# Decay and mix kept in PSUM, xs made before the accumulation, and D*x moved from ScalarE to GpSimd, in a fused Mamba-style layer

## The chip, the cores and the metric

One core of one Trainium2 chip runs the whole program. The metric is the device time of one execution in microseconds (us), as the median of several runs; smaller is better.

## The reference, cut to what matters

The input x has 2 sequences of 512 tokens with 512 channels. The first half of the layer normalises x and projects it to a gate, to x, B and C of a state-space model (128 heads of 64 channels in 8 groups, 128 states) and to one step size dt per head. x, B and C go through a causal convolution of 4 taps and a SiLU. Then, for each head, over chunks of tokens:

```
xs      = x * dt;   cum = cumsum(A * dt)
Y_diag  = ((C B^T) * exp(cum_i - cum_j), lower triangle) @ xs
states  = carried over chunks:  B^T (exp(cum_end - cum) * xs), decayed by exp(cum_end)
Y_off   = exp(cum) * (C @ states)
y       = (Y_diag + Y_off + D * x) * silu(gate)
out     = (y * rsqrt(mean over the group of y^2 + eps) * norm_w) @ out_proj.T
```

The result is normalised and added to x. The second half is a linear layer of 512 by 512 with a rank-8 correction from the two best of 28 experts; it too is normalised and added. Everything is fp32. The kernel reaches that with products of a high and a low part (hi*hi + hi*lo + lo*hi), so most operands exist twice.

## The kernel before, in words

Each engine has its own instruction list, written out by hand; engines meet only through semaphores. For each of the 2 sequences there is an opening, then 8 groups, then a closing part with the experts. Seven groups run in a hardware loop (`run_groups`), the eighth is written out apart (`last`). A group has 16 heads, taken as two halves of 8 heads, and each half goes through 4 chunks of 128 tokens: 8 **steps** s = 0 to 7, with h = s // 4 and chunk c = s % 4. While a step runs, the engines also prepare what later steps need: the projections ("tiles") of the next group's x, B and C with their convolution, the gate's projection, and the hi and lo parts of weights.

What each engine does in a step s, in its own order:

- TensorE (PE): the state product into `ps_s` (L687), the 24 products of `mix` with `xs` into `ps_y` (L695), `open_step(s+1)` (the exponents cum_i - cum_j of 8 heads into `ps_diff`, L635, and the transposed x into `ps_x`, L642), the gate's product, the turning of y (L726), the product with the carried state (L649), D*x turned into `ps_y` (L662), the tile products, and the output product. All long products go through one helper, so their lines are L504 to L506; they are told apart by their operands: wg is the gate, tile the projections, wo the output.
- ScalarE (ACT): `make_decay` for step s+1 (L935, exp of `ps_diff` into `decay`), `hi_xs` (L941), the gate's SiLU (L830), `yt_hi` (L1003), the square of y (L1008), parts of `wg_hi` in steps 2 and 6 (L801), `hi_mix` (L945, the bf16 high part of `mix`), then **`make_dx`** (L842, D*x for one block of 128 channels), the scale and bias of the convolution (`scale_conv`, L820), in steps 3 and 7 the scaling of `load_raw` (L807), the high part of the next tile (`hi_tile`, L793) and the SiLU of the convolution (L826). Exp and SiLU each bring a table load.
- VectorE (DVE): `make_xs` for step s+1 (L1345), `make_mix` (L1352, `mix` = min(`decay`, 1) * `gram`), `yt_lo` (L1410), `sum_out` (L1262, adds a finished output to `acc`), `lo_mix` (L1358), `y_off` (L1432), the three taps of each convolution (L1225), then `open_step` (state L1373 or L1376, `y_sum` L1382 or L1384) and `close_step` (takes the output product out of PSUM). In step 7 a second `sum_out` follows `close_step`.
- GpSimd (POOL): y = `y_sum` * gate (L1130), `lo_tile` (L1070), in steps 0 and 4 half of `wo_lo` (L1137), `make_xd` (L1106), `lo_xs` (L1112), in steps 2 and 6 `lo_load` (the low part of the next gate weights, L1078, four instructions), in steps 4 to 7 the small `rstd` (L1151), and `state_dec` (L1158).
- SyncE issues the DMAs; it waits for semaphores of the same kind.

`make_dx` runs 8 times in each of the first seven groups (by `ready_dx`: one block in steps 0, 2, 4 and 5, two blocks in steps 1 and 6), and 4 times in the last group and in each opening. `ps_diff` takes two of the eight PSUM banks; `decay` and `mix` are fp32 buffers of 128x1024 in SBUF, and they also serve at other times as `fin` and `hg` of the closing part.

Of the kernel before, what the change touches and what calls it, by code (L numbers as in the profile page):

```python
# [12 lines left out]
P = 128  # L13
# [77 lines left out]
def layer_kernel(nc, x_in, w_xbc, w_dt, w_gate, w_out, w_base, w_routed, w_lora_b, params,  # L91
                 dt_bias, a_log, ident_in, tri_in, rows_rhs_in, rows_lhs_in, expert_ids, out):
    cum_dram = nc.dram_tensor("cum_rows", [HEADS, CUM_ROWS, SEQ], BF16, kind="Internal").ap()
    with ExitStack() as ctx:
        def sb(name, shape, dt=F32):
            return ctx.enter_context(nc.sbuf_tensor(name, shape, dt))
# [35 lines left out]
        decay = sb("decay", [P, HALF_HEADS, P])  # L132
        mix = sb("mix", [P, HALF_HEADS, P])
# [55 lines left out]
        hg = mix[:, :, :].rearrange("p h i -> p (h i)")[:, 0:CHUNKS * LORA].rearrange("p (c n) -> p c n", c=CHUNKS)  # L189
        hg_t = hg_turn[0:LP, :, :].rearrange("p a (c t i) -> p (a c) t i", c=2, t=LT)  # L190
        fin = decay[:, :, :].rearrange("p (c a) i -> p c (a i)", c=2)
# [169 lines left out]
        def _(sp):  # L361
            sp.dma_start(part[:, :, :], x_in[0].rearrange("(c p) n -> p c n", p=P)).then_inc(x_loaded, 16)
            for dst, src in ((ident[:, :], ident_in), (tri[:, :], tri_in), (ids[:, :], expert_ids),
                             (lora_b[:, :, :], w_lora_b), (bias[:, :], dt_bias),
                             (alog_b[:, :], a_log.to_broadcast([P, HEADS])),
                             (decay[:, :, :].rearrange("p h i -> p (h i)"), rows_rhs_in),
                             (mix[:, 0, :], rows_lhs_in)):
                sp.dma_start(dst, src).then_inc(consts_in, 16)
# [130 lines left out]
        def _(pe):  # L499
# [88 lines left out]
            for b in range(BATCH):  # L588
# [38 lines left out]
                def open_step(g, s):  # L627

                    h, c = (s // CHUNKS) % 2, s % CHUNKS

                    pe.wait_ge(rows_in[s % 2], g * (32 * STEPS // 2) + 32 * (b * GROUPS * STEPS // 2 + s // 2 + 1))

                    pe.wait_ge(decay_done, done(b, g, s, 1))
                    for q in range(2):
                        last = nc.tensor.matmul(ps_diff[:, 4 * q:4 * q + 4, :].rearrange("p h i -> p (h i)"),  # L635
                                                rows_lhs[:, s % 2, :], rows_rhs[:, s % 2, 512 * q:512 * (q + 1)],
                                                start=True, stop=True)
                    last.then_inc(diff_done, 1)
# [149 lines left out]
        def _(act):  # L788
# [66 lines left out]
            for b in range(BATCH):  # L855
# [74 lines left out]
                def make_decay(g, s):  # L930


                    act.wait_ge(diff_done, done(b, g, s))
                    act.wait_ge(mix_done, done(b, g, s, 1))
                    nc.scalar.activation(decay[:, :, :], ps_diff[:, :, :], ACT.Exp).then_inc(decay_done, 1)  # L935
# [7 lines left out]
                def hi_mix(g, s):  # L943
                    act.wait_ge(mix_done, done(b, g, s))
                    nc.scalar.activation(mix_hi[:, :, :], mix[:, :, :], ACT.Copy).then_inc(mix_hi_done, 1)  # L945
# [7 lines left out]

                for t in range(HT):
                    make_dx(0, t, first_no(b, FIRST_TILES.index(("x0", t))) - b, 2)

                def ready_dx(g, s, last):

                    if s == 0:
                        return [(1, 0, first_no(b, HALF_0_TILES) - b if isinstance(g, int) and g == 0 else  # L960
                                 tile_no(b, g - 1, 6, 0, False) - b, 1)]
                    if s == 1:
                        return [(1, 1, tile_no(b, g - 1, 7, 0, False) - b, 1),
                                (1, 2, tile_no(b, g, 0, 0, last) - b, 1)]
                    if s == 2:
                        return [(1, 3, tile_no(b, g, 1, 0, last) - b, 1)]
                    if last or s < CHUNKS:
                        return []
                    return {4: [(0, 0, tile_no(b, g, 3, 1, last) - b, 2)], 5: [(0, 1, tile_no(b, g, 4, 0, last) - b, 2)],
                            6: [(0, 2, tile_no(b, g, 5, 0, last) - b, 2), (0, 3, tile_no(b, g, 5, 1, last) - b, 2)],  # L970
                            7: []}[s]
# [11 lines left out]
                def body(g, last):  # L983
                    steps = LAST_TILE_STEPS if last else TILE_STEPS
                    for s in range(STEPS):
# [37 lines left out]
                        for h_dx, t, made, which in ready_dx(g, s, last):  # L1023
                            make_dx(h_dx, t, made, which)
# [33 lines left out]
        def _(pool):  # L1058
# [23 lines left out]
            pool.sem_inc(y_done, CREDIT)  # L1082
            nc.gpsimd.memset(minus_half[:, :], -0.5)
# [9 lines left out]
            for b in range(BATCH):  # L1093
# [26 lines left out]
                def body(g, last):  # L1120
                    steps = LAST_TILE_STEPS if last else TILE_STEPS
                    for s in range(STEPS):
# [53 lines left out]
        def _(dve):  # L1176
# [106 lines left out]
            for slot in range(2):  # L1283
                nc.vector.tensor_copy(rows_rhs[:, slot, :], decay[:, :, :].rearrange("p h i -> p (h i)"))
                nc.vector.tensor_copy(rows_lhs[:, slot, :], mix[:, 0, :])
# [4 lines left out]
            for b in range(BATCH):  # L1290
# [57 lines left out]
                def make_mix(g, s):  # L1348

                    c = s % CHUNKS  # L1350
                    dve.wait_ge(decay_done, done(b, g, s))
                    nc.vector.scalar_tensor_tensor(out=mix[:, :, :], in0=decay[:, :, :], scalar=1.0,  # L1352
                                                   in1=gram[:, c:c + 1, :].to_broadcast([P, HALF_HEADS, P]),
                                                   op0=ALU.min, op1=ALU.mult).then_inc(mix_done, 1)

                def lo_mix(g, s):
                    dve.wait_ge(mix_hi_done, done(b, g, s))
                    nc.vector.tensor_tensor(mix_lo[:, :, :], mix[:, :, :], mix_hi[:, :, :],  # L1358
                                            ALU.subtract).then_inc(mix_lo_done, 1)
# [231 lines left out]
```

## Time and profile before

| | us |
|---|---|
| runs (3) | 1929.86, 1929.9, 1931.36; median 1929.9 |
| the profiled execution | 1931.11 |
| its span, first to last instruction | 1929.0 |

The profile describes one execution, whose span is 1929.0 us; the 2.1 us beside it lie before the first and after the last instruction. Busy time is a union for each engine. TensorE's matmuls overlap (one starts before the one ahead of it has left the array), so its start times say more than its durations. A wait in square brackets is idle time of that engine just before the instruction, with the instruction whose end released it.

### The profile page before, as it was taken

How to read it: one execution, taken by the hardware profiler on the slowest of the kernel's cores; microseconds unless marked ns; L12 is line 12 of the kernel's file. 1: busy time of each engine (PE TensorE's matmuls, PEld its weight loads, DVE VectorE, ACT ScalarE, POOL GpSimd, SP SyncE). 2: the span in 40 equal slices, each digit the busy share in tenths (PEclk: the TensorE clock that was granted, in tenths of full speed). 3: DMA queues.
4: the chain of work that ended last, by engine and by line, in shares of the span. 5: the costliest groups of instructions: out<-in, count | busy, mean ns of one | idle time of the engine just before them, and what ended most of it. 6: DMA issues, size and time to landing. Idle time of an engine off the chain costs nothing.

```text
span 1929.0 us, 33232 instructions
## 1 busy us (share of the span) xinstructions
PE 1782.9 (92%) x10792; PEld 1361.2 (71%) x10792; DVE 1439.4 (75%) x1945; ACT 1512.7 (78%) x2278; POOL 1134.7 (59%) x840
## 2 busy tenths in 40 slices
PE   5799999999999999998678999999999999999876
PEld 3677777777777777776556777777777777777654
DVE  5678778787878777776677787877777777877665
ACT  3888888888888888887258888888888888888851
POOL 3366666566666667565334665666656676666551
PEclk9899999999999999999789999999999999999997
DMA  4112121212212112111221211221112221211110
GB/s 137 60 51 73 67 72 39 77 65 74 67 44 78 66 66 64 52 50 46 94 77 55 79 64 48 72 72 66 48 68 67 72 67 45 94 50 66 45 55 22
DMA packets 48827, 124.15 MB, mean 64 GB/s; under 512 B 15136, under 2 KB 15648, under 8 KB 40336
## 3 DMA queue, kind: packets, MB, share of 16 engines
q1 hardware_dynamic: 48784, 123.60, 19.2%
q8 instruction: 24, 0.39, 0.1%
q14 instruction: 19, 0.16, 0.0%
HBM read 120.39 MB, written 2.88 MB: 64 GB/s over the span
## 4 chain that ended last, share of the span: by engine, by line
ACT 31%; DVE 25%; issue 20%; PE 17%; DMA 3%; POOL 2%; DVEq 1%; ACTq 1%; SPq 1%; POOLq 0%
DVE conv L1225 13%; ACT L935 5%; ACT L830 5%; ACT mix_hi L945 4%; PE ring L504 3%; ACT decay L935 3%; PE ring L505 3%; PE ring L506 3%; DVE mix L1352 3%; ACT yt_hi L1003 2%; ACT y_sq L1008 2%; ACT wg_hi L801 2%; DMA load_raw<-w_out 2%; ACT xs_hi L941 2%; ACT conv L820 1%
## 5 line engine op out<-in xcount | busy, mean ns | idle before, releaser
L1225 DVE SCALAR_TENSOR_TENSOR conv<-ring,par,conv 128x511 f32<-128x511 f32 (+2 forms) x480 | 355.9, 746 | 53.6 <-ACT conv L820 42.1
L1130 POOL TENSOR_TENSOR y<-y_sum,gate 128x512 f32<-128x512 f32 x128 | 167.5, 1309 | 298.2 <-DVE y_sum L1382 276.2
L1070 POOL TENSOR_TENSOR tile_lo<-tile_raw,tile_hi 128x512 fp32r<-128x512 f32 x162 | 235.4, 1461 | 178.5 <-ACT tile_hi L793 178.5
L1352 DVE SCALAR_TENSOR_TENSOR mix<-decay,gram 128x1024 f32<-128x1024 f32 x128 | 227.7, 1779 | 83.9 <-ACT decay L935 83.6
L504 PE MATMUL ring<-xn_hi,tile_hi 128*128 128x512 f32 x648 | 268.0, 414 | 5.5 <-DVE decay L1204 2.2
L1358 DVE TENSOR_TENSOR mix_lo<-mix,mix_hi 128x1024 bf16<-128x1024 f32 x128 | 198.0, 1547 | 85.6 <-ACT mix_hi L945 85.4
L506 PE MATMUL ring<-xn_hi,tile_lo 128*128 128x512 f32 x648 | 255.6, 394 | 0.0
L505 PE MATMUL ring<-xn_lo,tile_hi 128*128 128x512 f32 x648 | 255.2, 394 | 0.0
L504 PE MATMUL ring<-wo_hi,yt_hi 128*128 128x512 f32 x512 | 208.7, 408 | 31.9 <-DVE yt_lo L1410 31.8
L504 PE MATMUL ring<-wg_hi,xn_hi 128*128 128x512 f32 x536 | 221.5, 413 | 13.9 <-POOL wg_lo L1078 13.9
L1078 POOL TENSOR_TENSOR wg_lo<-load_raw,wg_hi 128x512 fp32r<-128x512 f32 x136 | 192.4, 1436 | 47.0 <-ACT wg_hi L801 47.0
L1410 DVE TENSOR_TENSOR yt_lo<-ps_x,yt_hi 128x512 fp32r<-128x512 f32 x128 | 88.3, 690 | 174.1 <-ACT yt_hi L1003 174.1
L826 ACT ACTIVATE x_cm<-conv 128x512 f32<-128x512 f32 x128 | 80.7, 631 | 170.1 <-DVE conv L1225 169.1
L506 PE MATMUL ring<-wg_hi,xn_lo 128*128 128x512 f32 x536 | 210.6, 393 | 0.0
L505 PE MATMUL ring<-wg_lo,xn_hi 128*128 128x512 f32 x536 | 210.1, 392 | 0.0
L505 PE MATMUL ring<-wo_lo,yt_hi 128*128 128x512 f32 x512 | 203.6, 398 | 0.0
L506 PE MATMUL ring<-wo_hi,yt_lo 128*128 128x512 f32 x512 | 203.5, 397 | 0.0
L1112 POOL TENSOR_TENSOR xs_lo<-xs,xs_hi 128x512 bf16<-128x512 f32 x128 | 185.8, 1452 | 7.7 <-ACT xs_hi L941 7.7
L830 ACT ACT_TABLE_LOAD x128 | 164.2, 1283 | 2.3
L935 ACT ACT_TABLE_LOAD x128 | 164.2, 1283 | 2.3
L1106 POOL TENSOR_TENSOR xd<-xs,end_dec 128x512 f32<-128x512 f32 x96 | 145.2, 1513 | 14.0 <-DVE xs L1345 14.0
L504 PEld LDWEIGHTS ring<-wo_hi,yt_hi 128*128 128x128 f32 x512 | 96.8, 189 | 71.2 <-issue 29.2
(180 smaller groups left out, 4557.8 us busy)
## 6 DMA issues: line engine op xcount, KB each, us to landing
tile_raw<-w_xbc SPq DMA_DIRECT2D x160, 256.0 KB, 2.6
load_raw<-w_gate SPq DMA_DIRECT2D x32, 1024.0 KB, 4.9
load_raw<-w_out SPq DMA_DIRECT2D x32, 1024.0 KB, 4.8
part<-x_in SPq DMA_DIRECT2D x2, 1024.0 KB, 6.1
rows_rhs<-cum_rows SPq DMA_DIRECT2D x128, 6.0 KB
rows_lhs<-cum_rows SPq DMA_DIRECT2D x128, 6.0 KB
load_raw<-w_base SPq DMA_DIRECT2D x2, 1024.0 KB, 5.4
x_cm<-x_in SPq DMA_DIRECT2D x2, 1024.0 KB, 5.1
```

The lines of the kernel that those rows point to most:

```text
L504: nc.tensor.matmul(dst, lh, rh, start=(k == 0), stop=False)
L505: nc.tensor.matmul(dst, lh, rl, start=False, stop=False)
L506: last = nc.tensor.matmul(dst, ll, rh, start=False, stop=(k == n - 1 and not group))
L830: nc.scalar.activation(gate[:, slot, :], ring[:, bank, :], ACT.Silu).then_inc(gate_done, 1)
L935: nc.scalar.activation(decay[:, :, :], ps_diff[:, :, :], ACT.Exp).then_inc(decay_done, 1)
L1070: nc.gpsimd.tensor_tensor(tile_lo[:, slot, :], tile_raw[:, slot, :], f(tile_hi[:, slot, :]), ALU.subtract).then_inc(tile_lo_done, 1)
L1078: last = nc.gpsimd.tensor_tensor(dst[:, k, 0:width], src, f(hi[:, k, 0:width]), ALU.subtract)
L1112: nc.gpsimd.tensor_tensor(xs_lo[:, :], xs[:, :], xs_hi[:, :], ALU.subtract).then_inc(xs_lo_done, 1)
L1130: nc.gpsimd.tensor_tensor(y[:, :], y_sum[:, :], gate[:, s % 2, :], ALU.mult).then_inc(y_done, 1)
L1225: ins = nc.vector.scalar_tensor_tensor(out=total[:, d:SEQ], in0=ring[:, bank, 0:SEQ - d], scalar=par[:, o + 3 - d:o + 4 - d], in1=total[:, ...
L1352: nc.vector.scalar_tensor_tensor(out=mix[:, :, :], in0=decay[:, :, :], scalar=1.0, in1=gram[:, c:c + 1, :].to_broadcast([P, HALF_HEADS, P] ...
L1358: nc.vector.tensor_tensor(mix_lo[:, :, :], mix[:, :, :], mix_hi[:, :, :], ALU.subtract).then_inc(mix_lo_done, 1)
```

## The change

`decay` and `mix` lose their SBUF buffers. The exponential is written back over `ps_diff`, `make_mix` reads it there and writes its result there, and `hi_mix` and `lo_mix` read it there. `ps_diff` is now in use until `lo_mix` has read it, so PE's `open_step` waits for `mix_lo_done` of the step before in place of `decay_done`; `make_decay` no longer waits for the `mix` before it. The buffers `fin` and `hg` get memory of their own.

`make_xs` of step s+2 is now called at the end of DVE's step s, right after `close_step`; before, it was the first call of DVE's step s+1. Nothing stands between these two places except in step 7, where the second `sum_out` does: there `make_xs` now comes ahead of that `sum_out` and no longer behind it.

`make_dx` leaves ScalarE's list. GpSimd makes D*x as a tensor_tensor with the factor of each channel repeated along the tokens, near the end of its step: after `lo_load` and `rstd`, ahead of the tile at the end of steps 3 and 7 and of `state_dec`. The four blocks of an opening are made by GpSimd before its first `make_xd`.

```
-        decay = sb("decay", [P, HALF_HEADS, P])
-        mix = sb("mix", [P, HALF_HEADS, P])
+        fin = sb("fin", [P, 2, HID])
+        hg_all = sb("hg_all", [P, CHUNKS, LORA])
...
-                    pe.wait_ge(decay_done, done(b, g, s, 1))
+                    pe.wait_ge(mix_lo_done, done(b, g, s, 1))
...
-                    act.wait_ge(mix_done, done(b, g, s, 1))
-                    nc.scalar.activation(decay[:, :, :], ps_diff[:, :, :], ACT.Exp).then_inc(decay_done, 1)
+                    nc.scalar.activation(ps_diff[:, :, :], ps_diff[:, :, :], ACT.Exp).then_inc(decay_done, 1)
...
-                    nc.scalar.activation(mix_hi[:, :, :], mix[:, :, :], ACT.Copy).then_inc(mix_hi_done, 1)
+                    nc.scalar.activation(mix_hi[:, :, :], ps_diff[:, :, :], ACT.Copy).then_inc(mix_hi_done, 1)
...
-            def make_dx(h, t, made, which):
-                act.wait_ge(conv_done, made)
-                o = PAR_D + which * HT + t
-                nc.scalar.activation(dx[:, h, t, :], x_cm[:, h, t, :], ACT.Copy,
-                                     scale=par[:, o:o + 1]).then_inc(dx_done, 1)
...
+            def make_dx(h, t, made, which):
+                pool.wait_ge(conv_done, made)
+                o = PAR_D + which * HT + t
+                nc.gpsimd.tensor_tensor(dx[:, h, t, :], x_cm[:, h, t, :], par[:, o:o + 1].to_broadcast([P, SEQ]),
+                                        ALU.mult).then_inc(dx_done, 1)
...
# GpSimd, body of a step, after lo_load and rstd
+                        if s == 0:
+                            pool.wait_ge(par_done, par_no(b, g))
+                        for h_dx, t, made, which in ready_dx(g, s, last):
+                            make_dx(h_dx, t, made, which)
                         if c == CHUNKS - 1 and next_tiles(s, last):
...
# VectorE
-                    nc.vector.scalar_tensor_tensor(out=mix[:, :, :], in0=decay[:, :, :], scalar=1.0,
+                    nc.vector.scalar_tensor_tensor(out=ps_diff[:, :, :], in0=ps_diff[:, :, :], scalar=1.0,
                                                    in1=gram[:, c:c + 1, :].to_broadcast([P, HALF_HEADS, P]),
...
-                    nc.vector.tensor_tensor(mix_lo[:, :, :], mix[:, :, :], mix_hi[:, :, :],
+                    nc.vector.tensor_tensor(mix_lo[:, :, :], ps_diff[:, :, :], mix_hi[:, :, :],
...
                 open_step(0, 0)
+                make_xs(0, 1)
...
-                        if not is_last(last, s):
-                            make_xs(g, s + 1)
...
                         close_step(g, s, last)
+                        if not (last and s >= STEPS - 2):
+                            make_xs(g, s + 2)
                         if s == STEPS - 1:
                             sum_out(c, drained(b, g, ("out", s), last), bg_no(b, g, c))
```

## Rows read from the trace of the kernel before

**Rows 1.** Window of one group: length, busy PE, PEld, DVE, ACT, POOL; clock, DMA.
```profile
1339.14:1446.62 107.48, 105.03 (x658) 80.54 (x655) 83.52 (x107) 91.50 (x139) 68.99 (x51) 1.00 0.19 65
```

**Rows 2.** Waits of PE: waiter, releaser, us in total, times, longest.
```profile
PE ring L504 <- DVE yt_lo L1410: 31.8, 43, 1.7
...
PE ring L504 <- POOL wg_lo L1078: 13.9, 30, 1.8
```

**Rows 3.** Timeline of PE around one turn of the loop; start, us, instruction.
```profile
1447.06 0.60 PE L642 MATMUL ps_x<-ident,x_cm 128*128 128x128 f32 x4
1447.95 0.49 PE L504 MATMUL ring<-wg_hi,xn_hi 128*128 128x512 f32 x1 [0.29 <-POOL wg_lo L1078]
...
1452.13 0.49 PE L504 MATMUL ring<-xn_hi,tile_hi 128*128 128x512 f32 x1
...
1455.50 0.50 PE L504 MATMUL ring<-wo_hi,yt_hi 128*128 128x512 f32 x1 [0.34 <-DVE yt_lo L1410]
...
1460.38 0.60 PE L642 MATMUL ps_x<-ident,x_cm 128*128 128x128 f32 x4
1460.74 0.48 PE L504 MATMUL ring<-wg_hi,xn_hi 128*128 128x512 f32 x1
...
1464.08 0.66 PE L726 MATMUL ps_x<-ident,y 128*128 128x128 f32 x4 [0.36 <-DVE xs L1345]
...
1469.77 0.49 PE L504 MATMUL ring<-wo_hi,yt_hi 128*128 128x512 f32 x1 [0.97 <-DVE yt_lo L1410]
...
1499.99 0.50 PE L504 MATMUL ring<-wg_hi,xn_hi 128*128 128x512 f32 x1 [0.42 <-POOL wg_lo L1078]
```

**Rows 4.** Groups by line and shape: busy, mean ns; idle before.
```profile
L1352 DVE SCALAR_TENSOR_TENSOR mix<-decay,gram 128x1024 f32<-128x1024 f32 x128 | 227.7, 1779 | 83.9 <-ACT decay L935 83.6
...
L1358 DVE TENSOR_TENSOR mix_lo<-mix,mix_hi 128x1024 bf16<-128x1024 f32 x128 | 198.0, 1547 | 85.6 <-ACT mix_hi L945 85.4
...
L1410 DVE TENSOR_TENSOR yt_lo<-ps_x,yt_hi 128x512 fp32r<-128x512 f32 x128 | 88.3, 690 | 174.1 <-ACT yt_hi L1003 174.1
...
L1137 POOL TENSOR_TENSOR wo_lo<-load_raw,wo_hi 128x1024 fp32r<-128x1024 f32 x32 | 85.6, 2676 | 69.4 <-ACT wo_hi L813 69.4
```

**Rows 5.** Timeline of DVE, steps 4 to 0.
```profile
1419.50 0.68 DVE L1376 TENSOR_TENSOR state<-ps_s,state_dec 128x512 f32<-128x512 f32 x1
...
1446.48 2.32 DVE L1225 SCALAR_TENSOR_TENSOR conv<-ring,par,conv 128x511 f32<-128x511 f32 x3 [1.38 <-ACT conv L820]
...
1461.90 1.52 DVE L1262 SCALAR_TENSOR_TENSOR acc<-out_tmp,rstd,acc 128x512 f32<-128x512 f32 x1
...
1465.51 3.42 DVE L1352 SCALAR_TENSOR_TENSOR mix<-decay,gram 128x1024 f32<-128x1024 f32 x1
```

**Rows 6.** Timeline of POOL, steps 4 to 7.
```profile
1417.14 1.04 POOL L1158 TENSOR_TENSOR state_dec<-state,chunk_dec 128x512 f32<-128x512 f32 x1
...
1443.60 4.22 POOL L1078 TENSOR_TENSOR wg_lo<-load_raw,wg_hi 128x512 fp32r<-128x512 f32 x3 [0.50 <-ACT wg_hi L801]
1447.77 0.54 POOL L1151 TENSOR_TENSOR rstd<-var,minus_half 128x1 f32<-128x1 f32 x1
1449.47 1.29 POOL L1130 TENSOR_TENSOR y<-y_sum,gate 128x512 f32<-128x512 f32 x1 [1.16 <-DVE y_sum L1382]
1450.72 1.28 POOL L1070 TENSOR_TENSOR tile_lo<-tile_raw,tile_hi 128x512 fp32r<-128x512 f32 x1
1451.95 2.03 POOL L1106 TENSOR_TENSOR xd<-xs,end_dec 128x512 f32<-128x512 f32 x1
...
1495.38 4.55 POOL L1078 TENSOR_TENSOR wg_lo<-load_raw,wg_hi 128x512 fp32r<-128x512 f32 x3 [0.17 <-ACT wg_hi L801]
```

**Rows 7.** Timeline of ACT, end of step 6 to step 0.
```profile
1444.45 1.33 ACT L842 ACTIVATE dx<-x_cm,par 128x512 f32<-128x512 f32 x2
...
1456.52 0.79 ACT L820 ACTIVATE conv<-ring,par 128x512 f32<-128x512 f32 x1
...
1467.34 0.59 ACT L1003 ACTIVATE yt_hi<-ps_x 128x512 fp32r<-128x512 f32 x1
```

More of the change, by code:

```diff
@@ L188, in layer_kernel @@
         routed = ps_diff[:, :, :].rearrange("p (c a) i -> p c (a i)", a=ROUTED // P)
-        hg = mix[:, :, :].rearrange("p h i -> p (h i)")[:, 0:CHUNKS * LORA].rearrange("p (c n) -> p c n", c=CHUNKS)
+        hg = hg_all
         hg_t = hg_turn[0:LP, :, :].rearrange("p a (c t i) -> p (a c) t i", c=2, t=LT)
-        fin = decay[:, :, :].rearrange("p (c a) i -> p c (a i)", c=2)
         consts_in, consts_done = sem("consts_in"), sem("consts_done")
@@ L365, in _ @@
                              (alog_b[:, :], a_log.to_broadcast([P, HEADS])),
-                             (decay[:, :, :].rearrange("p h i -> p (h i)"), rows_rhs_in),
-                             (mix[:, 0, :], rows_lhs_in)):
+                             (fin[:, :, :].rearrange("p c n -> p (c n)"), rows_rhs_in),
+                             (hg_all[:, 0, 0:P], rows_lhs_in)):
                 sp.dma_start(dst, src).then_inc(consts_in, 16)
@@ L952, in hi_next @@
                         hi_tile(slot, g * (16 * TILES_G // 2) + 16 * (n0 // 2 + 1))
[L954 to L971, printed above, removed]
                 make_decay(0, 0)
@@ L1022, in body @@
                             act.wait_ge(par_done, par_no(b, g))
-                        for h_dx, t, made, which in ready_dx(g, s, last):
-                            make_dx(h_dx, t, made, which)
                         for i, tile in enumerate(steps[s]):
@@ L1112, in lo_xs, with ready_dx @@
                     nc.gpsimd.tensor_tensor(xs_lo[:, :], xs[:, :], xs_hi[:, :], ALU.subtract).then_inc(xs_lo_done, 1)
+                pool.wait_ge(par_done, par_no(b, -1))
+                for t in range(HT):
+                    make_dx(0, t, first_no(b, FIRST_TILES.index(("x0", t))) - b, 2)
+                def ready_dx(g, s, last):
+                    if s == 0:
+                        return [(1, 0, first_no(b, HALF_0_TILES) - b if isinstance(g, int) and g == 0 else
+                                 tile_no(b, g - 1, 6, 0, False) - b, 1)]
+                    if s == 1:
+                        return [(1, 1, tile_no(b, g - 1, 7, 0, False) - b, 1),
+                                (1, 2, tile_no(b, g, 0, 0, last) - b, 1)]
+                    if s == 2:
+                        return [(1, 3, tile_no(b, g, 1, 0, last) - b, 1)]
+                    if last or s < CHUNKS:
+                        return []
+                    return {4: [(0, 0, tile_no(b, g, 3, 1, last) - b, 2)], 5: [(0, 1, tile_no(b, g, 4, 0, last) - b, 2)],
+                            6: [(0, 2, tile_no(b, g, 5, 0, last) - b, 2), (0, 3, tile_no(b, g, 5, 1, last) - b, 2)],
+                            7: []}[s]
                 pool.wait_ge(cum_exps, 2 * b + 2)
@@ L1152, in body @@
                                                     ALU.pow).then_inc(rstd_done, 1)
+                        if s == 0:
+                            pool.wait_ge(par_done, par_no(b, g))
+                        for h_dx, t, made, which in ready_dx(g, s, last):
+                            make_dx(h_dx, t, made, which)
                         if c == CHUNKS - 1 and next_tiles(s, last):
@@ L1283, in _ @@
             for slot in range(2):
-                nc.vector.tensor_copy(rows_rhs[:, slot, :], decay[:, :, :].rearrange("p h i -> p (h i)"))
-                nc.vector.tensor_copy(rows_lhs[:, slot, :], mix[:, 0, :])
+                nc.vector.tensor_copy(rows_rhs[:, slot, :], fin[:, :, :].rearrange("p c n -> p (c n)"))
+                nc.vector.tensor_copy(rows_lhs[:, slot, :], hg_all[:, 0, 0:P])
             nc.vector.tensor_copy(mix_lo[:, 0, 0:1], ident[:, 0:1])
```

## The prediction

> **What bounds the kernel now.** I read the window of one group in the loop first: of 107.48 us TensorE is busy for 105.03, ScalarE for 91.50, VectorE for 83.52, GpSimd for 68.99, and TensorE runs at its 2.4 GHz level (granted clock 1.00) [rows 1]. So inside the loop the work of ScalarE and VectorE is mostly covered by TensorE, and taking busy time off them buys nothing in itself. What can be had is the 2.45 us that TensorE stands still in each group, and the next view, TensorE's own timeline, says where that is: five places, with 0.29, 0.34, 0.36, 0.97 and 0.42 us of idle time, 2.38 in all [rows 3].
>
> The idle time is not the whole price of a stop. Where the gate's product follows the turned x without a wait, it starts 0.36 us after it (1460.38 to 1460.74); where it waits for wg_lo it starts 0.89 us after it (1447.06 to 1447.95) [rows 3]. That is 0.53 later, with 0.29 shown as idle, because the busy bar of the instruction before hides the rest. I count 0.2 us on top of each stop: 2.38 + 5 x 0.2 = 3.4 us a group. 14 groups run in the loop (7 for each sequence), so about 47 us of stops are there. The list of TensorE's waits agrees on who is to blame: yt_lo from VectorE 31.8 us, wg_lo from GpSimd 13.9 us [rows 2].
>
> **Decay and mix in PSUM.** No transfer or instruction goes away. The longest group of VectorE, the mix, takes 1779 ns on average and mix_lo 1547 [rows 4], but these are means over two kinds. Mix and mix_lo have two inputs in SBUF. Where GpSimd works beside them, both sides stretch: the mix at 1465.51 takes 3.42 us, xd on GpSimd 2.03, three parts of wg_lo 4.55 [rows 5, 6]. Where the other operand comes from PSUM the time is steady: yt_lo 690 ns in the mean of 128, three taps of a convolution 2.32 [rows 4, 5]. From yt_lo, 512 elements in 0.69, I put 1024 elements of the new form at 2 x 0.69 = 1.38 at the most, and by the best I see the stretch is gone: 1.3 us each. VectorE then gains (1.78 - 1.3 + 1.55 - 1.3) x 128 = 93 us of busy time, and GpSimd loses its stretch where it met these two. No row shows VectorE or ScalarE writing to PSUM; from below I bound that at 1.3, from above by the worst mix, 3.42, and take 1.3, as the inputs are of the form of yt_lo. Even at 3.42 step 0 would only be where it is, since its mix takes that now [rows 5]. ScalarE's exp and copy keep their length.
>
> The price of the new wait in open_step is nothing: TensorE has waited for the same mix_lo before the 24 products that stand ahead of it. The dropped wait of the exp is worth nothing, as that mix was long past.
>
> What it buys on the path is wg_lo. In step 2 the last three parts start at 1495.38 and take 4.55; at the 1.29 us of an undisturbed GpSimd subtraction of that shape (tile_lo 1.28, y 1.29) they take 3.8 to 3.9, and end at 1499.2 instead of 1499.93 [rows 6]. TensorE's stop at 1499.99, 0.42 + 0.2 = 0.62, goes. In step 6 three parts take 4.22 and become 3.85, and mix_lo and xs_lo ahead no longer collide; the stop at 1447.95, 0.49, goes [rows 3, 6].
>
> **xs ahead of the accumulation.** At 1461.90 VectorE adds to acc for 1.52 us, and xs, behind it, holds up TensorE at 1464.08 for 0.36 + 0.2 = 0.5 us [rows 3, 5]. With xs in front this stop goes. The addition now stands before the parameters and the mix of step 0, where the exp is late anyway. This edit is one instruction in eight steps.
>
> **D*x on GpSimd.** ScalarE drops 8 instructions of 0.66 us a group (1.33 for two [rows 7]). The two of step 6 count: VectorE waited 1.38 us for the convolution behind them (1446.48) [rows 5], so the taps, the SiLU and the exp of step 7 move up by 1.2 us, and yt_lo of step 7 is no longer late: 0.34 + 0.2 = 0.5 us less.
>
> On GpSimd two blocks now stand between rstd (ends 1448.31) and y of step 7 (1449.47) [rows 6]. Price of one: GpSimd's product with a factor repeated along the row, state_dec, takes 1.04 alone, xd 2.03 in collision [rows 6]. These are my bounds; I take 1.05, since the partners of collision have moved to PSUM. With wg_lo 0.8 us earlier (0.4 from its own parts; the other 0.4 is an estimate, half of what the shorter mix_lo and mix give VectorE a step sooner), rstd ends at 1447.5, the blocks at 1449.6, y at 1450.9 and tile_lo at 1452.2, against 1452.0 now. TensorE began that product at 1452.13 and without its stop for wg_lo could at 1451.6 [rows 3], so this is a new stop of about 0.6 us. Step 7 pays it in each group. Elsewhere GpSimd has room: state_dec of step 4 would move from 1418.18 to 1419.2, and VectorE takes it at 1419.50 [rows 5, 6]. GpSimd's added 133 us (128 x 1.04) are about what it gets back from the collisions.
>
> The Trainium skill speaks against this edit: "GPSIMD Engine Reference", section "Engine selection", keeps elementwise work of two inputs off GpSimd, as about twice as slow as VectorE. Its 4497 ns for 2048 elements give an estimate of 1.12 us for 512, and by it the new stop would be 0.15 us longer, 2 us over the run; the trace's 1.04 is below it.
>
> **Step 0, the largest stop.** From the convolution of step 7 (1456.52) to yt_hi of step 0 (1467.34) ScalarE runs 10.8 us without a pause [rows 7]; yt_hi, yt_lo and the signals take 1.5 more, so 12.3 from that convolution to the output product (the 1.5 from the 0.59 and 0.69 of the two [rows 4, 7] and an estimated 0.2 for signals). It starts late now because ScalarE was late; afterwards it starts when the tile product of step 7 is done: 1452.2 and the 2.8 that it lasts (1452.13 to 1455.50, less 0.34 + 0.2 [rows 3]) make 1455.0, and 0.2 for the signal. yt_lo is then ready at 1455.2 + 12.3 = 1467.5. TensorE itself needs from the output product of step 7 to that of step 0 14.27 us today (1455.50 to 1469.77), less 0.56 and 1.17 of stops, 12.5 [rows 3]; from 1455.0 that is 1467.5 too. So the stop of 0.97 + 0.2 goes, but with nothing to spare, and the mix of 3.42 that now stands before yt_lo must be short.
>
> **The sum.** Around step 7 to step 0 TensorE arrives at 1467.5 against 1469.77: 2.2 us, which I round down to 2.0. With 0.6 from step 3 it is 2.6 us a group, 14 x 2.6 = 36 us. In the two last groups, where waits for wg_lo of 13.9 - 14 x (0.29 + 0.42) = 4.0 us are left over from the loop [rows 2, 3], I take half, 2 us. The opening gives nothing: GpSimd has its four blocks done while it waits for xs. 1931.1 (the profiled execution: span 1929.0 and 2.1 around it) less 38 is 1893; the median of the runs is 1.2 below that execution, so I say 1892 us.
>
> **Rivals.** (A) ScalarE's chain stays: step 0 is held by 12.3 us of ScalarE whatever goes before, and the boundary gives back nothing. Against it stands that this chain starts with a convolution that waits for ScalarE itself. Left are 0.6 x 14 + 2 = 10 us: 1920. (B) Slower: GpSimd becomes the bound in step 7. Each 0.1 us more for a block of D*x moves the tile product of step 7 by 0.2. At 2.03 the gain of 2.6 falls to 0.6; from 2.35 on it is a loss. The farthest row is wo_lo with twice the elements, 2676 ns [rows 4]; at that price the group loses 0.65, and the time is 1931 + 9 - 2 = 1938. For it speaks that the chain wg_lo, rstd, two blocks, y, tile_lo has no slack; against it that 1.04 is seen for the same form. (C) All stops go, the new one too, and the last groups gain as well: 14 x 3.4 + 8 = 55 us, 1875. (D) The change does nothing: the freed engines were covered, and the moved stops take the place of the old, 1930.
>
> **Chances.** Forecast (gain of 25 to 48 us) 0.62; A (4 to 25) 0.20; C 0.06; D 0.04; B 0.08. A measurement of this kernel tells 0.2%, 4 us, from no change. Faster by more 0.88, within it 0.04, slower 0.08. The range runs from C's edge, 1876, to just short of A's end, 1917; by these chances it holds 8 in 10. The forecast alone is 1882 to 1905.
>
> **What would show it.** Right: mix and mix_lo in one narrow group near 1.3 us each; xd, xs_lo and wg_lo on GpSimd at 1.04 to 1.3; no wait of TensorE for xs, hardly one for wg_lo; in step 7 a short new wait for y or tile_lo; D*x on GpSimd at 1.05. Wrong: yt_lo of step 0 still late by about 1 us (A); D*x above 2 us with tile_lo as TensorE's largest wait (B); mix above 2 us in PSUM, or stretched as before, by which the reason with the two inputs falls.

## The result, and the profile after

The changed kernel takes 1871.0 us in the median of 4 runs (1868.7 to 1872.4) against 1930.2 us: a ratio of 0.9691 with a 95% interval of 0.9674 to 0.9708. Faster, as forecast, but by 59 us where 38 were expected, and 5 us below the range. The profiled execution has a span of 1869.1 us (before: 1929.0), 59.9 less.

The window of one group in the loop (start and end, length, then busy PE, PEld, DVE, ACT, POOL, the clock, DMA), the answer to [rows 1]:

```profile
1300.71:1404.40 103.69, 103.14 (x645) 80.91 (x652) 76.30 (x107) 86.57 (x130) 66.90 (x59) 1.00 0.20 67
```

A group is 3.79 us shorter, and TensorE stands still for 0.55 us in place of 2.45 (0.4 of the 0.55 is only shown: 8 of the 16 records of `ps_diff` in the group are missing from this trace; in another run of the same kernel, where none is missing, a group has 0.13). So about 2.3 us of the 3.8 were idle time; the other 1.5 came out of TensorE's "busy" time, where the tail of the matmul before a stop covers part of the stop. GpSimd is no busier, 66.90 against 68.99 us, although it now makes D*x.

TensorE's waits (waiter, releaser, us in total, times, longest), as in [rows 2]:

```profile
PE ring L504 <- DVE yt_lo L1412: 12.7, 15, 1.7
...
PE ps_x L726 <- POOL y L1129: 7.5, 4, 2.1
...
PE ring L504 <- POOL wg_lo L1049: 2.0, 2, 1.0
...
PE ring L504 <- POOL tile_lo L1041: 1.0, 2, 0.5
```

yt_lo was late 43 times and wg_lo 30 times; now 15 and 2, and by TensorE's timeline all of these lie in the first and the last group of a sequence (12 of the 15, and both for wg_lo, in the last). The wait for y is no new one: it was 7.5 us in 4 times before, too. TensorE's timeline around the turn of the loop, to be laid beside [rows 3] (start, duration, instruction):

```profile
1404.62 0.60 PE L642 MATMUL ps_x<-ident,x_cm 128*128 128x128 f32 x4
1404.97 0.47 PE L504 MATMUL ring<-wg_hi,xn_hi 128*128 128x512 f32 x1
...
1408.16 0.60 PE L726 MATMUL ps_x<-ident,y 128*128 128x128 f32 x4
...
1409.33 0.50 PE L504 MATMUL ring<-xn_hi,tile_hi 128*128 128x512 f32 x1
...
1412.17 0.40 PE L504 MATMUL ring<-wo_hi,yt_hi 128*128 128x512 f32 x1
...
1416.95 0.60 PE L642 MATMUL ps_x<-ident,x_cm 128*128 128x128 f32 x4
1417.31 0.48 PE L504 MATMUL ring<-wg_hi,xn_hi 128*128 128x512 f32 x1
...
1424.74 0.50 PE L504 MATMUL ring<-wo_hi,yt_hi 128*128 128x512 f32 x1
```

No row has a wait in brackets. From the turned x of step 7 to the output product of step 0 it was 22.71 us (1447.06 to 1469.77 [rows 3]) and is 20.12 (1404.62 to 1424.74). The groups of VectorE and GpSimd by line and shape (busy, mean ns, idle before), as in [rows 4]:

```profile
L1355 DVE SCALAR_TENSOR_TENSOR ps_diff<-ps_diff,gram 128x1024 f32<-128x1024 f32 x128 | 157.3, 1229 | 54.1 <-ACT ps_diff L927 53.8
L1361 DVE TENSOR_TENSOR mix_lo<-ps_diff,mix_hi 128x1024 bf16<-128x1024 f32 x128 | 156.5, 1223 | 84.5 <-ACT mix_hi L937 84.3
...
L1049 POOL TENSOR_TENSOR wg_lo<-load_raw,wg_hi 128x512 fp32r<-128x512 f32 x136 | 174.6, 1308 | 62.3 <-ACT wg_hi L801 60.1
...
L1059 POOL TENSOR_TENSOR dx<-x_cm,par 128x512 f32<-128x512 f32 x128 | 131.9, 1043 | 0.0
L1085 POOL TENSOR_TENSOR xd<-xs,end_dec 128x512 f32<-128x512 f32 x96 | 100.4, 1046 | 6.1 <-DVE xs L1348 6.1
```

The mix fell from 1779 to 1229 ns, mix_lo from 1547 to 1223. D*x costs GpSimd 1.04 us a block, and all 96 of xd now take that. GpSimd's timeline in steps 6 and 7, as in [rows 6]:

```profile
1400.41 3.81 POOL L1049 TENSOR_TENSOR wg_lo<-load_raw,wg_hi 128x512 fp32r<-128x512 f32 x3 [0.46 <-ACT wg_hi L801]
1404.18 0.54 POOL L1150 TENSOR_TENSOR rstd<-var,minus_half 128x1 f32<-128x1 f32 x1
1404.68 2.04 POOL L1059 TENSOR_TENSOR dx<-x_cm,par 128x512 f32<-128x512 f32 x2
1406.67 1.30 POOL L1129 TENSOR_TENSOR y<-y_sum,gate 128x512 f32<-128x512 f32 x1
1407.93 1.27 POOL L1041 TENSOR_TENSOR tile_lo<-tile_raw,tile_hi 128x512 fp32r<-128x512 f32 x1
1409.16 1.04 POOL L1085 TENSOR_TENSOR xd<-xs,end_dec 128x512 f32<-128x512 f32 x1
```

wg_lo ends at 1404.22, 0.40 us before the turned x of that step; before, 0.76 after it (1443.60 + 4.22 against 1447.06 [rows 3, 6]). The two blocks, y and tile_lo follow without a gap, tile_lo ends at 1409.20, and the tile product starts at 1409.33. ScalarE's chain of step 0, as in [rows 7]:

```profile
1412.37 0.78 ACT L820 ACTIVATE conv<-ring,par 128x512 f32<-128x512 f32 x1 [0.17 <-PE ring L506]
...
1423.19 0.59 ACT L976 ACTIVATE yt_hi<-ps_x 128x512 fp32r<-128x512 f32 x1
```

It is still 10.82 us from the convolution to yt_hi, without a pause. But it now begins by waiting for TensorE. The page's chain of work that ended last says the same in shares: TensorE 44% (before 17%), ScalarE 11% (31%), VectorE 10% (25%), and GpSimd 15% (2%), of which D*x is 2: GpSimd's list is now in part on the path.

To see where the time went I use one measure for all kernels below: the time from the start of the exponents (`ps_diff`, L635) in one of TensorE's steps to that in its next, as the median over 12 groups of the loop (all but the first of each sequence). Steps 1, 2, 5 and 6 are the same within 0.05 us in all kernels. The last column is the median of the runs. The kernel before was run again beside the experiments, and the ratios below are to these runs: 1931.65 us beside the first four, 1930.39 beside the next four, 1930.23 beside the last two.

| us | step 7 | step 0 | step 3 | step 4 | group | run |
|---|---|---|---|---|---|---|
| before | 13.35 | 14.49 | 15.00 | 13.02 | 107.44 | 1930 |
| after | 12.34 | 12.68 | 14.33 | 12.80 | 103.69 | 1871.0 |
| PSUM alone | 12.59 | 13.37 | 14.32 | 13.14 | 104.96 | 1893.0 |
| xs order alone | 13.35 | 14.06 | 15.03 | 13.01 | 107.00 | 1925.8 |
| D*x alone | 14.50 | 13.90 | 15.04 | 13.29 | 108.27 | 1941.4 |
| PSUM and D*x | 12.37 | 12.68 | 14.32 | 12.80 | 103.73 | 1870.7 |
| PSUM and xs order | 12.60 | 13.36 | 14.32 | 13.09 | 104.90 | 1890.6 |
| changed, D*x early | 11.97 | 12.76 | 14.32 | 12.80 | 103.41 | 1866.1 |
| changed, a block more | 13.33 | 12.68 | 14.33 | 12.80 | 104.69 | 1884.1 |
| changed, mix in SBUF | 12.81 | 12.68 | 14.82 | 13.24 | 105.13 | 1893.2 |
| changed, decay in SBUF | 13.32 | 12.67 | 14.32 | 12.80 | 104.66 | 1888.0 |

### The profile page after: what moved, and what is told of

Read it like the earlier page. It is cut to its first block, busy times and chain, and to the rows that moved or that the text cites. A ratio compares the mean times of both kernels' runs of the same rounds, so it can differ in the third digit from the quotient of the medians.

```text
span 1869.1 us, 33020 instructions
## 1 busy us (share of the span) xinstructions
PE 1753.2 (94%) x10664; PEld 1365.3 (73%) x10792; DVE 1332.0 (71%) x1945; ACT 1433.8 (77%) x2150; POOL 1106.4 (59%) x968
## 4 chain that ended last, share of the span: by engine, by line
PE 44%; issue 15%; POOL 15%; ACT 11%; DVE 10%; DMA 3%; SPq 1%; POOLq 0%; DVEq 0%; ACTq 0%
PE ring L504 10%; PE ring L506 10%; PE ring L505 10%; POOL wg_lo L1049 5%; POOL tile_lo L1041 4%; DVE conv L1228 3%; PE ps_s L687 3%; DMA load_raw<-w_out 2%; PE ps_y L695 2%; PE ps_s L649 2%; POOL xs_lo L1091 2%; POOL dx L1059 2%; ACT L830 1%; ACT wo_hi L813 1%; PE ps_x L642 1%
## 5 line engine op out<-in xcount | busy, mean ns | idle before, releaser
L1041 POOL TENSOR_TENSOR tile_lo<-tile_raw,tile_hi 128x512 fp32r<-128x512 f32 x162 | 206.8, 1284 | 202.0 <-ACT tile_hi L793 202.0
L1361 DVE TENSOR_TENSOR mix_lo<-ps_diff,mix_hi 128x1024 bf16<-128x1024 f32 x128 | 156.5, 1223 | 84.5 <-ACT mix_hi L937 84.3
L1049 POOL TENSOR_TENSOR wg_lo<-load_raw,wg_hi 128x512 fp32r<-128x512 f32 x136 | 174.6, 1308 | 62.3 <-ACT wg_hi L801 60.1
L1355 DVE SCALAR_TENSOR_TENSOR ps_diff<-ps_diff,gram 128x1024 f32<-128x1024 f32 x128 | 157.3, 1229 | 54.1 <-ACT ps_diff L927 53.8
L820 ACT ACTIVATE conv<-ring,par 128x512 f32<-128x512 f32 x160 | 124.9, 781 | 55.8 <-PE ring L506 55.8
L1091 POOL TENSOR_TENSOR xs_lo<-xs,xs_hi 128x512 bf16<-128x512 f32 x128 | 149.4, 1167 | 2.3 <-ACT xs_hi L933 2.3
L504 PEld LDWEIGHTS ring<-xn_hi,tile_hi 128*128 128x128 f32 x648 | 123.5, 191 | 33.9 <-issue 5.0
```

Of the source, the lines that this page charges most:

```text
L504: nc.tensor.matmul(dst, lh, rh, start=(k == 0), stop=False)
L1041: nc.gpsimd.tensor_tensor(tile_lo[:, slot, :], tile_raw[:, slot, :], f(tile_hi[:, slot, :]), ALU.subtract).then_inc(tile_lo_done, 1)
L1049: last = nc.gpsimd.tensor_tensor(dst[:, k, 0:width], src, f(hi[:, k, 0:width]), ALU.subtract)
L1355: nc.vector.scalar_tensor_tensor(out=ps_diff[:, :, :], in0=ps_diff[:, :, :], scalar=1.0, in1=gram[:, c:c + 1, :].to_broadcast([P, HALF_HEA ...
L1361: nc.vector.tensor_tensor(mix_lo[:, :, :], ps_diff[:, :, :], mix_hi[:, :, :], ALU.subtract).then_inc(mix_lo_done, 1)
```

## The experiments

My theory (theory 1 in the expectations): PSUM takes the second SBUF input from the mix and mix_lo and so ends their collisions with GpSimd; with that done, D*x off ScalarE frees the chain of convolution, exp and yt_hi, and its place on GpSimd costs a short stop in step 7. Against it stand the rivals of the prediction, and for the collisions, that it is the output in PSUM that makes those instructions short.

**PSUM alone.**

```
-  nc.scalar.activation(decay[:, :, :], ps_diff[:, :, :], ACT.Exp)
+  nc.scalar.activation(ps_diff[:, :, :], ps_diff[:, :, :], ACT.Exp)
-  scalar_tensor_tensor(out=mix, in0=decay, in1=gram ...)      # mix_hi, mix_lo read mix
+  scalar_tensor_tensor(out=ps_diff, in0=ps_diff, in1=gram ...) # and read ps_diff
```

> Only decay and mix move to PSUM; D*x stays on ScalarE, xs behind the accumulation. Theory 1 (the collisions between VectorE and GpSimd were the larger part of what the change removes): both stops for wg_lo go, xd, xs_lo and wg_lo on GpSimd drop to 1.04 to 1.3 us, and the stop of step 0 shrinks; about 2 us a group and 4 in the last groups, so near 1898 us. Theory 2 (ScalarE's D*x was the larger part, as ScalarE's chain sets the late yt_lo): only the two stops for wg_lo go, 1.1 us a group, near 1914 us.

1893.0 us, ratio 0.9801 (0.9783 to 0.9819): theory 1, and 5 us more than it gave. Step 3 has its whole gain from this part, and step 0 gets 1.12 of its 1.81 us. The mix, not ScalarE, was the last to hold yt_lo there. In the trace before, ScalarE's yt_hi of step 0 is done at 1467.93 (1467.34 + 0.59 [rows 7]), but VectorE's yt_lo starts only where the mix of 3.42 ends (1465.51 + 3.42 = 1468.93 [rows 5]):

```profile
1468.86 0.68 DVE L1410 TENSOR_TENSOR yt_lo<-ps_x,yt_hi 128x512 fp32r<-128x512 f32 x1
```

With the mix at 1.23 us, and D*x still on ScalarE, TensorE no longer waits for yt_lo in step 0 of these groups. The stop for wg_lo is gone from the loop, too; what stays is yt_lo, mostly in step 7 and in the last groups, and xs:

```profile
PE ring L503 <- DVE yt_lo L1408: 21.7, 32, 1.6
...
PE ps_x L725 <- DVE xs L1343: 5.0, 14, 0.4
```

**xs order alone.**

```
+  if not (last and s >= STEPS - 2): make_xs(g, s + 2)   # after close_step, ahead of sum_out
-  if not is_last(last, s): make_xs(g, s + 1)            # first in the next step
```

> Only the order of xs and the second accumulation changes. Both theories: the stop of TensorE for xs in step 0 (0.5 us a group) goes, but the same step stops again for yt_lo, which hangs on ScalarE and on the mix of 3.42 us and does not move; so the gain is passed on and lost, 1927 to 1931 us. If the 0.5 us counts by itself: 1923 us.

1925.8 us, ratio 0.9971 (0.9961 to 0.9982): 5.8 us less, outside the 1927 to 1931 that I expected. Step 0 gets 0.43 us shorter, which times 14 is 6.0. I had taken it that the mix of 3.42 us in step 0 stays; it does not (VectorE, then GpSimd):

```profile
1675.04 1.22 DVE L1352 SCALAR_TENSOR_TENSOR mix<-decay,gram 128x1024 f32<-128x1024 f32 x1
```

```profile
1675.19 3.32 POOL L1137 TENSOR_TENSOR wo_lo<-load_raw,wo_hi 128x1024 fp32r<-128x1024 f32 x1 [2.19 <-ACT wo_hi L813]
```

Now the mix starts 0.15 us ahead of wo_lo on GpSimd; it takes 1.22 us, and wo_lo 3.32. Before, it started 0.42 us behind wo_lo and took 3.42, and wo_lo 2.76. So TensorE's wait for yt_lo fell (31.8 to 27.5 us) in place of growing, but TensorE's wait for y_off, which stands behind a mix_lo of 2.12 us, rose from 1.6 us and took back about half of what step 0 had won (TensorE is 0.88 us ahead at the output product, 0.43 at the end):

```profile
PE ps_s L687 <- DVE y_off L1431: 6.9, 18, 0.6
```

**D*x alone.**

```
-  nc.scalar.activation(dx[:, h, t, :], x_cm[:, h, t, :], ACT.Copy, scale=par[:, o:o + 1])
+  nc.gpsimd.tensor_tensor(dx[:, h, t, :], x_cm[:, h, t, :], par[:, o:o + 1].to_broadcast([P, SEQ]), ALU.mult)
```

> Only D*x moves to GpSimd. Theory 1: GpSimd still collides with mix and mix_lo, so wg_lo is as late as before and two blocks of D*x of 1.04 to 2 us come behind it, so that y and tile_lo of step 7 become late; against that ScalarE is earlier by 1.3 us. Near 1925 us, 1915 to 1940. Theory 2: the gain of ScalarE carries over, near 1895 us.

1941.4 us, ratio 1.0054 (1.0032 to 1.0075): slower by 0.5%, and just above the 1915 to 1940 that I expected. The groups of both engines show why:

```profile
L1355 DVE SCALAR_TENSOR_TENSOR mix<-decay,gram 128x1024 f32<-128x1024 f32 x128 | 252.2, 1971 | 79.2 <-ACT decay L928 79.2
...
L1059 POOL TENSOR_TENSOR dx<-x_cm,par 128x512 f32<-128x512 f32 x128 | 165.2, 1303 | 0.0
```

More work on GpSimd meets the same two instructions of VectorE: the mix goes from 1779 to 1971 ns, and D*x takes 1303 in place of 1043. Two of TensorE's waits have grown (before: tile_lo 1.8 us in 3 times, y 7.5 in 4):

```profile
PE ring L504 <- POOL tile_lo L1042: 16.6, 16, 1.1
...
PE ps_x L726 <- POOL y L1129: 13.2, 20, 2.1
```

This is rival B, in its place (step 7 grows by 1.15 us). Step 0 still gains 0.59.

**PSUM and D*x, xs order as before.** The two edits above together.

> The whole change without the new place of xs. Theory 1: the accumulation ahead of xs collides less, but holds xs back by 0.7 us; the stop of step 0 for xs stays in part, 0.2 to 0.5 us a group, so 1874 to 1878 us. If xs costs nothing once the rest is done: 1871 us.

1870.7 us, ratio 0.9693 (0.9674 to 0.9712): all of the gain. The order of xs is worth nothing here: with ScalarE rid of D*x, the addition to acc starts 1.09 us after the turned x of step 0, where it was 1.48 in PSUM alone and 1.52 before [rows 3, 5], and xs behind it is in time. And the parts don't add: against the 1931.65 us beside them, -38.7 and +9.7 us make -29, together they give -61.

**The changed kernel again,** with no edit, as the measure for the next three.

> The changed kernel itself once more, beside the next three on one chip, so that differences of 0.2% can be told. Both theories: 1871 us within 2, a ratio of 0.969 to the kernel before, and 0.33 us of a stop of TensorE in front of step 7's tile product in each group.

1872.6 us (1868.9 to 1872.9), ratio 0.9694 (0.9681 to 0.9708).

**D*x early.** The call moves from behind rstd to in front of the subtraction for wg_lo.

```
+  for h_dx, t, made, which in ready_dx(g, s, last): make_dx(h_dx, t, made, which)
   if s == CHUNKS - 2: lo_load(wg_lo, wg_hi, gate_no(b, g, 1))
   if s == STEPS - 2 and not last: lo_load(wg_lo, wg_hi, gate_no(b, g + 1, 0))
   ...                                                   # rstd
-  for h_dx, t, made, which in ready_dx(g, s, last): make_dx(h_dx, t, made, which)
```

> The changed kernel with D*x moved ahead of the subtraction that makes wg_lo, instead of behind rstd. In step 6 GpSimd stands 1.75 us for wg_hi just there. Theory 1 (the last stop in the loop is the two blocks in front of y and tile_lo of step 7, rival B's place at a small price): the blocks go into that pause, y and tile_lo of step 7 come about 1.5 us earlier, the 0.33 us goes, 14 x 0.33 = 4.6 us: 1866 us. Rival (the blocks end 0.3 us into wg_lo's turn and wg_lo has no slack): the stop for wg_lo comes back with as much, 1871 us.

1866.1 us (1865.0 to 1870.4), ratio 0.9675 (0.9662 to 0.9688); the intervals of the two ratios still overlap; what tells the two apart is step 7 in their traces. GpSimd in steps 6 and 7:

```profile
1391.54 1.17 POOL L1089 TENSOR_TENSOR xs_lo<-xs,xs_hi 128x512 bf16<-128x512 f32 x1
1392.65 2.06 POOL L1057 TENSOR_TENSOR dx<-x_cm,par 128x512 f32<-128x512 f32 x2
1394.65 5.51 POOL L1048 TENSOR_TENSOR wg_lo<-load_raw,wg_hi 128x512 fp32r<-128x512 f32 x4
1400.12 0.54 POOL L1152 TENSOR_TENSOR rstd<-var,minus_half 128x1 f32<-128x1 f32 x1
1401.00 1.29 POOL L1127 TENSOR_TENSOR y<-y_sum,gate 128x512 f32<-128x512 f32 x1 [0.34 <-DVE y_sum L1383]
```

The two blocks fill what was a pause, y now waits for VectorE and not for them, and step 7 takes 11.97 us in place of 12.34. So 0.37 us was the price of the blocks' place. Step 0 gets 0.08 longer: a little of it is passed on. Net 0.28 a group, 4 us a run; the medians of this chip differ by 6.5. It is the fastest version here.

**One block more.** Behind the two blocks of step 6, a third product of the same kind into a buffer that nothing reads.

```
+  if s == STEPS - 2:
+      nc.gpsimd.tensor_tensor(spare[:, :], x_cm[:, 0, 2, :], par[:, PAR_D:PAR_D + 1].to_broadcast([P, SEQ]), ALU.mult)
```

> The changed kernel with one more product of the kind of D*x on GpSimd in step 6, behind its two, into a buffer that nothing reads. Theory 1 (in step 7 TensorE waits for y and tile_lo behind these blocks, with no slack left): each group is 1.04 us longer, 14 x 1.04 = 14.6 us: 1886 us, with TensorE waiting for y or tile_lo in step 7. Rival (GpSimd has room there, the 0.33 us is something else): 1871 to 1874 us.

1884.1 us, ratio 0.9763 (0.9748 to 0.9778). Step 7 grows by 0.99 us for a block of 1.05; times 14 that is 13.9, where the medians of this chip differ by 11.4 (in the trace of the changed kernel's run on this chip the first step of a sequence was up to 1.24 us longer, and step 4 of the first group 0.65, which the loop's groups don't show). TensorE now stops for y in step 7:

```profile
1418.50 0.66 PE L726 MATMUL ps_x<-ident,y 128*128 128x128 f32 x4 [0.75 <-POOL y L1128]
```

There is no slack left at this place: rival B's slope holds, only its starting point was better than I had reckoned.

**PSUM and xs order, D*x on ScalarE.**

> Decay and mix in PSUM and xs ahead of the accumulation, D*x still on ScalarE. Alone the first gave 1893.0 us and still had TensorE waiting for xs 5.0 us (14 times) and for yt_lo 21.7 us. Theory 1 (a stop that is removed is kept, at 0.3 to 0.57 us for that of xs): 14 x 0.4 = 5.6 us less, 1887 us. Rival (rival A's chain: yt_lo of step 0 is held by ScalarE, so what xs gives back is lost at yt_lo): 1893 us, with the wait for yt_lo longer by about 5 us.

1890.6 us, ratio 0.9793 (0.9778 to 0.9808). Between the two forecasts, but the rival is right on the cause: step 0 takes 13.36 us, as without the order of xs (13.37). The stop for xs has gone, and yt_lo has taken it over (21.7 us before):

```profile
PE ring L503 <- DVE yt_lo L1407: 29.6, 46, 1.6
```

ScalarE's timeline says who holds it:

```profile
1427.82 0.80 ACT L819 ACTIVATE conv<-ring,par 128x512 f32<-128x512 f32 x1
...
1438.65 0.59 ACT L1001 ACTIVATE yt_hi<-ps_x 128x512 fp32r<-128x512 f32 x1
```

It is the same 10.83 us, but the convolution at its head has no wait: ScalarE comes late to it itself, behind the two D*x of step 6. In the changed kernel it waits there for TensorE. Rival A's chain exists; taking D*x off ScalarE is what moves it off the path.

**Mix in SBUF, decay in PSUM.** The mix has one SBUF input, mix_lo two again.

```
-  scalar_tensor_tensor(out=ps_diff, in0=ps_diff, in1=gram ...)
+  scalar_tensor_tensor(out=mix, in0=ps_diff, in1=gram ...)    # mix_hi, mix_lo read mix,
...                                                            # open_step waits for mix_done
```

> The changed kernel with the decay in PSUM but the mix written to its old buffer in SBUF, so that the mix has one input in SBUF as in the changed kernel, and mix_lo again two. Theory 1 (what stretches is an instruction of VectorE with two inputs in SBUF beside GpSimd's work): the mix stays at 1.23 us, mix_lo goes back to 1.5 us on average with single ones above 2, GpSimd's partners stretch with it, above all wg_lo, which mix_lo meets in steps 2 and 6. Time between 1871 and 1910: about 1890. Rival (it is the output in PSUM that makes them short): the mix, written to SBUF, goes back to 1.78 us, mix_lo with it.

**Decay in SBUF, mix in PSUM.** The mix has two SBUF inputs again, mix_lo one.

```
-  scalar_tensor_tensor(out=ps_diff, in0=ps_diff, in1=gram ...)
+  scalar_tensor_tensor(out=ps_diff, in0=decay, in1=gram ...)  # exp writes decay, and
...                                                            # waits for the mix before
```

> The changed kernel with the decay in its old buffer in SBUF and the mix written to PSUM, so that the mix has again two inputs in SBUF and mix_lo one. Theory 1 (two inputs in SBUF): mix_lo stays at 1.22 us, the mix goes back to about 1.8 us on average with single ones of 2.5 to 3.5, and D*x, xd and xs_lo on GpSimd stretch where they meet it. Time about 1900, as the mix of step 0 stands before yt_lo, which TensorE waits for. Rival (the output in PSUM makes it short): the mix stays at 1.23 us and the time at 1871.

Mix in SBUF: 1893.2 us, ratio 0.9805 (0.9786 to 0.9825). Decay in SBUF: 1888.0 us, ratio 0.9776 (0.9755 to 0.9798). The groups of the first:

```profile
L1360 DVE TENSOR_TENSOR mix_lo<-mix,mix_hi 128x1024 bf16<-128x1024 f32 x128 | 170.4, 1331 | 87.6 <-ACT mix_hi L937 87.4
L1354 DVE SCALAR_TENSOR_TENSOR mix<-ps_diff,gram 128x1024 f32<-128x1024 f32 x128 | 156.6, 1223 | 68.5 <-ACT ps_diff L927 67.4
...
L1049 POOL TENSOR_TENSOR wg_lo<-load_raw,wg_hi 128x512 fp32r<-128x512 f32 x136 | 192.3, 1435 | 69.4 <-ACT wg_hi L801 69.4
```

And of the second:

```profile
L1355 DVE SCALAR_TENSOR_TENSOR ps_diff<-decay,gram 128x1024 f32<-128x1024 f32 x128 | 210.0, 1641 | 56.2 <-ACT decay L928 56.2
L1361 DVE TENSOR_TENSOR mix_lo<-ps_diff,mix_hi 128x1024 bf16<-128x1024 f32 x128 | 156.6, 1223 | 85.7 <-ACT mix_hi L938 83.6
...
L1042 POOL TENSOR_TENSOR tile_lo<-tile_raw,tile_hi 128x512 fp32r<-128x512 f32 x162 | 262.3, 1627 | 200.7 <-ACT tile_hi L793 200.7
```

Where the output lies plays no part: the mix written to SBUF takes 1223 ns, the mix written to PSUM with two SBUF inputs 1641. Nor is PSUM faster in itself: the shortest mix before took 1.21 us. In each kernel the instruction with two inputs in SBUF stretches, and with it what GpSimd does beside it: wg_lo goes back to 1435 ns beside mix_lo, and TensorE's step 3 to 14.82 us; tile_lo goes to 1627 beside the mix, and step 7 to 13.32. One collision of the second kernel, in VectorE's, GpSimd's and TensorE's timelines:

```profile
1421.09 1.63 DVE L1355 SCALAR_TENSOR_TENSOR ps_diff<-decay,gram 128x1024 f32<-128x1024 f32 x1 [1.16 <-ACT decay L928]
```

```profile
1421.58 2.25 POOL L1042 TENSOR_TENSOR tile_lo<-tile_raw,tile_hi 128x512 fp32r<-128x512 f32 x1
```

```profile
1423.96 0.49 PE L504 MATMUL ring<-xn_hi,tile_hi 128*128 128x512 f32 x1 [1.11 <-POOL tile_lo L1042]
```

tile_lo, 1.27 us in the changed kernel, takes 2.25; TensorE stands for 1.11, and step 7 is 0.98 longer. Both kernels stretched less than I expected: mix_lo 1.33 in place of 1.5, the mix 1.64 in place of 1.8 (single ones up to 3.42), and of GpSimd's work D*x did not meet the mix in the second (1.04). The Trainium skill has this as a rule ("SBUF — State Buffer", section "Who interferes with whom"): an instruction of VectorE with two inputs in SBUF contends with one of GpSimd that reads SBUF, one with at most one such input doesn't, outside the modes that use two ports. The trace agrees in all eight places (two instructions in four kernels: before, after and these two).

## Why the prediction was too small

The direction was right, and so was the mechanism in outline: the collisions end, ScalarE comes off the path, and step 7 gets a short new stop. What failed is the sum: it charged the new stop of step 7 at 0.6 us a group where it adds 0.2, it undervalued the old stops, and it had 2 us for openings and last groups. Its total also hides a wrong split between the parts, the second point below. Measured terms, from the table and the two traces (medians times 14):

| term | predicted, us | measured, us |
|---|---|---|
| around step 7 to step 0 | 14 x 2.0 = 28 | 14 x (1.01 + 1.81) = 39.5 |
| step 3 (wg_lo) | 14 x 0.6 = 8 | 14 x 0.67 = 9.4 |
| step 4 | 0 | 14 x 0.22 = 3.1 |
| steps 2 to 4 of the two last groups | 2 | 2.3 + 3.7 = 6.0 |
| first step of each sequence (not firm, see below) | 0 | 1.1 + 1.1 = 2.2 |
| sum | 38 | 60.2 (span: 59.9) |

- **The sum around step 7 to step 0** is the step that failed most, 11.5 of the 22 us. The new stop that I charged at 0.6 us is the largest part, about half of it. D*x was priced right (1.05 against 1.04), but wg_lo comes 1.16 us earlier relative to TensorE (0.40 before the turned x in place of 0.76 after it) where I had said 0.8, half of it as an estimate. So the stop is 0.37 to 0.38 us: from the turning of y to the tile product TensorE takes 1.17 us in the changed kernel and 0.79 in the early version, whose step 7 is 0.37 shorter. Before, the tile product already started 0.19 us late there (0.98), so 0.2 is what the stop adds, 0.4 us a group less than I charged.
- **What PSUM buys on the path** I put at the two stops for wg_lo, 1.1 us a group, and the largest stop, yt_lo of step 0, I laid to ScalarE's late start, with a short mix only as a condition. PSUM alone gives 2.48 (107.44 to 104.96): 0.76 in step 7, 1.12 in step 0, 0.68 in step 3. Of step 0 only the last 0.69 come with D*x off ScalarE: until then its chain stands just behind the stop for xs, as the run with PSUM and xs order shows.
- The old stops were worth more than the 0.2 us that I put on top of each. Laid side by side start by start, the two traces give 0.56 (wg_lo, step 7), 0.63 (yt_lo, step 7), 0.57 (xs), 1.23 (yt_lo, step 0) and 0.67 (wg_lo, step 3), 3.66 in all against my 3.4. Another 0.2 a group went when I rounded 2.2 down to 2.0.
- **Step 0 "with nothing to spare"** was right: it lost its whole stop, and where step 7 gets 0.37 us faster still, the first 0.08 of stop is back in step 0.
- **The opening and the last groups.** The opening had no row behind it; I called it nothing because GpSimd is done in time, and did not ask what ScalarE gains by it. By these traces the part of both is 6.2 us too small, but the opening's 2.2 is not firm: the first steps of the two sequences take 11.44 and 10.94 us before, 10.31 and 9.81 after, and 11.27 and 10.45 in the changed kernel again. That they are shorter because ScalarE is rid of its four blocks is an argument; no run was made for that alone. Of the last groups' 6.0 us, PSUM alone has 5.7. The wait for wg_lo there fell from 1.81 and 1.80 us to 1.02 each, 1.6 in all, near my 2; yt_lo of step 2, for which I had no term, fell from 1.09 and 1.04 to 0.45 and 0.43, 1.3 more. What gave the rest stays open. With terms as loose as these, that the sum comes within 0.3 us of the span is in part luck.
- **Step 4** has no stop that the profile marks. It is 0.3 us longer in the two kernels with PSUM and D*x on ScalarE (13.14, 13.09) than with PSUM and D*x on GpSimd (12.80), which speaks for the block of D*x on ScalarE in that step; no run moved that block alone, and without PSUM the step is longer with D*x on GpSimd (13.29). I had looked only at what waits for state_dec on GpSimd. The 0.22 is the loop's: in the first group of the run step 4 took 13.14 before and 13.89 after.
- **xs ahead of the accumulation** I credited with 0.5 us a group as a part of its own. It keeps 0.43 alone, where it moves the mix of step 0 out of its collision; nothing beside the other two; and beside PSUM nothing that can be told (ratios 0.9793 and 0.9801, intervals that overlap, the same step 0). There, what it takes away is taken over by yt_lo as long as D*x is on ScalarE, and is gone anyway when it isn't.
- **Rivals.** B was refuted for the whole change and is real for D*x alone (slower by 9.7 us). A's chain was refuted for the whole change and is real without the D*x edit. C, in which all stops go, was closest with 1875: all did but the 0.37 us of step 7, and the last groups gave 6 us.
- **The rule against the edit.** The estimate that I took from the Trainium skill ("GPSIMD Engine Reference", section "Elementwise — side-by-side cycle accounting"), 1.12 us for a block, stands against a measured 1.04. The Trainium skill's advice there to keep such work off GpSimd (section "Engine selection") is borne out by D*x alone, and not by D*x beside PSUM, where it gives 22 us.

## What to carry to other kernels

When two engines stretch each other, look for what they share (here: a second SBUF input of VectorE beside GpSimd's work) and remove that before moving work onto either; the same move of D*x cost 10 us with the collisions and gave 22 without them. Parts of a change that relieve one chain don't add up, so price them in the order in which one exposes the next. And a term that goes times 14 is neither rounded nor left at zero without a row: list openings and last rounds as places of their own.

## What was not expected of the hardware

Collision is a matter of single instructions: in the changed kernel no mix, mix_lo, xd or D*x is above 1.25 us, before it 74 of the 128 mixes were above 1.5 and single ones at 3.42 [rows 5]. Which side pays can turn on a few tenths of a microsecond: mix and wo_lo of step 0 swapped 3.42 and 2.76 us for 1.22 and 3.32 when the mix came to start first. And the exponential in place, in PSUM, is not slower than into SBUF: 1008 ns on average (after) against 1027 (before).
